# Two attention layers on eight cores: VectorE's roundings of later weights placed in other steps of layer 0

### What is the reference?

```python
qkv = jnp.einsum('oc,bcn->bon', w_qkv, x.reshape(B, C, N)).reshape(B, 3, nh, hd, N)
q, k, v = (qkv[:, 0], qkv[:, 1], qkv[:, 2])
attn = jax.nn.softmax(jnp.einsum('bhdn,bhdm->bhnm', q, k) * hd ** (-0.5), axis=-1)
out = jnp.einsum('bhnm,bhdm->bhdn', attn, v).reshape(B, C, N)
out = jnp.einsum('oc,bcn->bon', w_proj, out).reshape(B, C, H, W)
return group_norm(out) * gamma + beta + x
```

### Which lines change?

Only the table `LOW_SLOTS` changes: five of VectorE's roundings go to a later step (or a later step and another place) and one goes to an earlier step; the number, order and content of all instructions is otherwise the same. ScalarE's steps (`WEIGHT_SETS`) stay. All the moved entries belong to layer 0: to the second and third set (pair 1), the fifth (pair 2) and the sixth (pair 3). In the row of busy times below, the last three columns are the granted clock, the DMA share and GB/s.

```diff
-LOW_SLOTS = (((19, 0), (21, 0), (23, 0), (25, 2)), ((4, 2), (6, 2), (8, 2), (10, 2)), ((22, 1), (23, 2), (25, 2), (26, 2)), ((5, 2), (7, 0), (23, 2), (25, 2)), ((10, 1), (11, 0), (19, 2), (20, 1)), ((8, 2), (11, 2), (12, 2), (13, 2)), ((19, 0), (21, 0), (23, 0), (25, 2)), ((5, 2), (6, 0), (21, 2), (25, 2)))
+LOW_SLOTS = (((19, 0), (21, 0), (23, 0), (25, 2)), ((4, 2), (6, 2), (10, 2), (12, 2)), ((21, 2), (23, 2), (25, 2), (26, 2)), ((5, 2), (7, 0), (23, 2), (25, 2)), ((13, 2), (15, 0), (19, 2), (20, 1)), ((8, 2), (11, 2), (12, 2), (15, 2)), ((19, 0), (21, 0), (23, 0), (25, 2)), ((5, 2), (6, 0), (21, 2), (25, 2)))
```

### What does the profiler show before the change?

The page is one execution under the profiler, slowest core; times in us unless marked ns, Lnnn a source line. Parts: engine busy times, 40 slices in busy tenths (PEclk is TensorE's granted clock), DMA queues, the critical chain, the costliest instruction groups (busy, mean ns, idle before and its releaser), DMA issues.

```text
span 479.7 us, 14807 instructions; the slowest of 8 cores (475.8 to 479.7 us)
## 1 busy us (share of the span) xinstructions
PE 447.1 (93%) x5705; PEld 258.5 (54%) x5705; DVE 313.7 (65%) x470; ACT 345.5 (72%) x444; POOL 335.6 (70%) x312
## 2 busy tenths in 40 slices
PE   6888899999999799999988698999999999999996
PEld 3244357556755466566564243475557545665653
DVE  3788386878787965856687663775575768661043
ACT  4538786988797868994646288679887978788810
POOL 2329867889878968993015568687888788989910
PEclk9899999999999999999999889999999999999999
DMA  7804000000201002000000010000000010000004
GB/s 196 286 10 127 2 1 3 1 3 3 65 6 33 15 1 68 3 2 3 2 0 2 3 42 2 1 2 4 2 2 3 3 40 8 4 3 2 3 34 143
DMA packets 8276, 13.58 MB, mean 28 GB/s; under 512 B 912, under 2 KB 5264, under 8 KB 8208
## 3 DMA queue, kind: packets, MB, share of 16 engines
q1 hardware_dynamic: 8208, 12.63, 8.8%
HBM read 10.50 MB, written 2.10 MB: 26 GB/s over the span
## 4 chain that ended last, share of the span: by engine, by line
PE 74%; DVE 8%; issue 6%; POOL 4%; DMA 2%; ACT 2%; SPq 1%; DVEq 0%; ACTq 0%; POOLq 0%
PE g_bank L644 20%; PE s_bank L736 17%; PE o_bank L765 7%; PE m_bank L657 6%; PE s_bank L678 5%; PE o_bank L769 5%; PE o_bank L767 5%; POOL p_lo L541 4%; DVE maxes L1157 3%; DMA x_f<-x 2%; DVE maxes L1159 2%; PE s_bank L779 2%; PE s_bank L802 1%; PE g_bank L698 1%; PE m_bank L678 1%
## 5 line engine op out<-in xcount | busy, mean ns | idle before, releaser
L541 POOL TENSOR_TENSOR p_lo<-p_f,p_hi 128x512 f16<-128x512 f32 x252 | 293.2, 1195 | 54.3 <-ACT p_hi L1024 53.8
L1157 DVE TENSOR_REDUCE maxes<-m_bank 128x2 f32<-128x1024 f32 x112 | 137.0, 1223 | 65.4 <-PE m_bank L657 64.9
L1021 ACT ACTIVATE p_f<-s_bank 128x1024 f32<-128x1024 f32 x128 | 132.8, 1037 | 49.4 <-PE s_bank L736 46.2
L1024 ACT ACTIVATE p_hi<-s_bank 128x1024 f16<-128x1024 f32 x128 | 132.7, 1037 | 0.0
L765 PEld LDWEIGHTS o_bank<-v,p_hi 128*128 128x128 f16 x960 | 87.4, 97 | 39.0 <-issue 36.1
L765 PE MATMUL o_bank<-v,p_hi 128*128 128x65 f16 x960 | 100.5, 195 | 4.2 <-POOL p_lo L541 3.6
L767 PE MATMUL o_bank<-v,p_hi 128*128 128x64 f16 x960 | 100.0, 193 | 0.0
L769 PE MATMUL o_bank<-v,p_lo 128*128 128x65 f16 x960 | 99.6, 194 | 0.0
L767 PEld LDWEIGHTS o_bank<-v,p_hi 128*128 128x128 f16 x960 | 88.2, 99 | 2.8
L769 PEld LDWEIGHTS o_bank<-v,p_lo 128*128 128x128 f16 x960 | 88.3, 98 | 0.0
L657 PE MATMUL m_bank<-k_hi,q_hi 64*128 64x512 f16 x256 | 53.8, 386 | 13.5 <-DVE maxes L1157 8.6
(11 more groups left out here) (263 smaller groups left out, 762.5 us busy)
## 6 DMA issues: line engine op xcount, KB each, us to landing
w_in<-w_qkv SPq DMA_DIRECT2D x5, 768.0 KB, 5.9
x_f<-x SPq DMA_DIRECT2D x8, 256.0 KB, 7.8
y<-w_proj SPq DMA_DIRECT2D x4, 512.0 KB, 4.1
out<-y SPq DMA_DIRECT2D x7, 256.0 KB, 2.8
y<-w_qkv SPq DMA_DIRECT2D x2, 768.0 KB, 13.1
w_in<-w_qkv SPq DMA_DIRECT2D x4, 192.0 KB, 6.2
q_shift<-shift_rows SPq DMA_DIRECT2D x32, 1.0 KB
out<-y SPq DMA_DIRECT2D x2, 128.0 KB, 2.7
```

The lines of the kernel that those rows point to most:

```text
L541: pool.tensor_tensor(p_lo[:, place(S, h), :], p_f32[:, S % RING, half_cols(h)], p_hi[:, place(S, h), :], ALU.subtract).then_inc(p_rest, 1)
L1021: act.activation(whole, source, ACT.Exp, scale=EXP_SCALE)
L1024: act.activation(high, source, ACT.Exp, scale=EXP_SCALE).then_inc(p_made, 1)
L1157: dve.tensor_reduce(maxes[:, to:other + 1:other - to], m_bank[:, :, :], AX.X, ALU.max).then_inc(max_read, 1)
```

### What were the times without the change?

| | |
|---|---|
| time, median of 3 runs | 480.01 us (479.76 to 480.33) |
| the profiled execution | 481.26 us |
| its span, slowest core (all cores) | 479.7 us (475.8 to 479.7) |
| PE busy | 447.1 us, 93% |
| VectorE busy | 313.7 us, 65% |
| ScalarE busy | 345.5 us, 72% |
| GpSimd busy | 335.6 us, 70% |
| L1106, VectorE's weight roundings of 128x384, 24 of them | 24.1 us |
| L1157, VectorE's reads of maxima, 112 of two banks | 137.0 us |
| chain of waits that ended last, by engine | PE 74%, DVE 8%, issue 6%, POOL 4% |

### Did it help?

Change in run time: -0.32%.

The changed kernel took 478.36 us, the median of 6 runs (477.79 to 478.99), beside 479.86 us for the kernel before on the same chip: 1.5 us less, a ratio of 0.9968 with a 95% interval of 0.9955 to 0.998 (1.0 to 2.2 us). The profiled execution took 478.02 us; the spans of its cores are 474.2 to 476.5 us. Every ratio in this document is taken over fast runs alone, against runs of the kernel before on the same chip, since in a few runs the granted clock of one die fell and the kernel took 500 to 540 us, whichever kernel it was.

The account below looks back on a forecast made before the run. TensorE was taken to pace layer 0's attention steps, stopped by VectorE's maxima reads and GpSimd's p_lo. Pair 2's 0.8, pair 1's 0.2, the clock's 0.2 and nothing for pair 3 gave about 1.2 us off 480.0: 478.8 us, range 477.0 to 480.3.

Parts of the forecast that it names:

- Pair 2, forecast 0.8 us: Layer 0, pair 2: moving one of two roundings (2.67 us together) from before the maxima read removes TensorE's 0.81 us wait.
- Pair 1, forecast 0.2 us: Layer 0, pair 1, 80 to 130 us: of TensorE's 0.3 us of waits for row maxima, 0.2 us comes back.
- The clock, forecast 0.2 us: Behind TensorE's p_lo wait, granted clock 0.62 for 3 us loses 1.1 us of work; 0.2 us comes back on average.
- GpSimd as the end of the long wait: TensorE's later 2.21 us wait is for GpSimd's p_lo; GpSimd starting some 0.8 us earlier ends it that much earlier.
- The feared loss: Roundings just before the key differences delay these and GpSimd's subtraction: adds 1.3 us, less 0.8 gained, about 480.5 us; slower 0.14.

### Why was the prediction right, and where its terms were off?

**What shortened the kernel.** Two reads of row maxima by VectorE ended too late for TensorE, because two weight roundings were queued ahead of each; the change took both out of the one queue and one out of the other. In pair 2 the roundings of together 2.67 us stood ahead of the read; with these two alone moved to later steps, and nothing else changed, they shortened the time between ScalarE's exponentials of steps 38 and 39 from 6.08 to 5.08 us, and the kernel to 0.9974 of its time (0.9964 to 0.9984). In pair 1 the first of two roundings of together 1.98 us was moved one step ahead, alone, and the steps 28 to 29 went from 3.25 to 2.71 us. The second set's move to later steps gave 0.06 us between steps 22 and 23; where these come from was not looked into. Together this is 1.59 us in the steps 0 to 43 of layer 0, beside a measured 1.50 us (479.86 to 478.36 us, interval 1.0 to 2.2 us).

**Pair 2, forecast 0.8 us: right in the mechanism, a little small.** The forecast said that one of the two roundings leaves the queue ahead of the read, about half of 2.67 us and more than the recorded wait of 0.81 us. In fact both left it; with one of them put back, the steps still took 5.09 us, so half was indeed enough. The wait of 0.81 us went, and 0.99 us came back. From the last score matmul to the maxima matmul 1.18 us became 0.22 us, 0.96 us. A recorded wait begins at the end of the matmul before it, but the matmuls of 0.38 us here start 0.22 us apart when nothing holds them, so this wait cost its length and another 0.16 us of lost overlap, 0.97 us. The Trainium skill, "TensorE: Matmul & The Clock Gate", Part 2, says that the drain of one matmul overlaps the fill of the next and gives 215.7 ns as the measured gap for 512 columns; the trace's 0.22 us agrees.

**Pair 1, forecast 0.2 us: three times too small.** 0.60 us came back, 0.54 of it from the third set. The wait that the rows showed was 0.3 us (0.35 us in the timeline), and with the lost overlap of 0.16 us it is 0.51 us. The forecast put it below even its recorded length; it had no reason in the rows for that.

**The clock, forecast 0.2 us: nothing of it can be seen.** The forecast expected back a part of what the low clock costs behind the long wait. There, in step 43, the granted clock falls to 0.50, the level of 1.2 GHz, for some microseconds: on six of eight cores before and on all eight after. Ahead of the fall TensorE was busy for 0.58 of 3 us (160 to 163 us in the changed kernel). What this costs differs from core to core in one execution: from step 43 to 45 it takes 8.54 us where the clock stayed up, and up to 11.24 us. The mean over the cores was 9.78 us before and 10.17 us after; over seven kernels that share the long wait it was 9.78 to 10.17, so 0.39 us can't be told from their scatter. The four of them with the second set's roundings moved lie at 10.02 to 10.17 us and the three without at 9.78 to 9.98; with one profiled execution of each it stays open whether that is chance. The change left the wait as it was, and a gain of 0.2 us from the clock is not there. So the forecast of 1.2 us came near the measured 1.5 us partly because this term stood in for what pair 1 and pair 2 had too little.

**GpSimd as the end of the long wait: wrong.** The prediction read from the profile that TensorE stands 2.21 us for GpSimd's p_lo, and argued that this wait would end earlier because GpSimd would start earlier. GpSimd's idle time ahead of its p_lo did shrink from 2.31 to 1.62 us, and the wait did move along with the steps ahead of it, as forecast, and stayed 2.2 us long. But the matmul there opens a new bank of sums and waits for VectorE's division of the sums before it as well as for p_lo. TensorE goes on 0.36 to 0.37 us after the division's end, before and after the change. A p_lo ends 0.32 to 0.34 us ahead of TensorE too, which is why the profile names it; it is not the one that the matmul needs, which by the code had ended at 132.77 us where TensorE went on at 163.39 us. With the rounding ahead of the division put behind it, and GpSimd's block of eight p_lo as long as before at 10.04 us, the wait was 0.43 us, the profile named the division, the clock stayed at 1.00, and the kernel took 0.9917 of its time (0.9889 to 0.9944). So in all three places VectorE's queue held TensorE. The sum of the forecast did not depend on who ended this wait, as long as it kept its length; that the 0.8 us were not lost again was right for another reason than the one given.

**The feared loss, roundings that make the key differences late: not there.** The way to a slower kernel was that the roundings moved to just ahead of the key differences push these back, for 1.3 us. The steps 39 to 43, which hold the key differences and GpSimd's subtraction of them, took 10.77 us before and after. VectorE still stood idle for 0.76 us between the second rounding and the next read of maxima.

**Rules about steps, and what they are worth.** The moved entries follow two rules: never two roundings in one step, and none beside the key differences. Neither decides. Two roundings together in step 38 took 2.73 us and cost nothing; one alone in step 37, ahead of the read that used to be late, cost nothing either; two together in pair 3, with no read of maxima behind them, never had a price. A rounding put right behind the key differences of step 40 made the kernel faster than the change did, 0.9937 (0.9921 to 0.9952), and the rows show how: the next rounding behind it took 0.57 us instead of 1.51 us, and the division that TensorE waits for came as much earlier. The room ahead of the next result that TensorE asks for decides, not the count in a step.

### What carries over to other kernels?

Price a filler instruction by the slack of the next result behind it in the same queue, read as the time from that result's end to the moment when its reader asks for it; below the slack it is free, and two are as free as one. Take its length from the place where it goes, since that changes with its neighbours on GpSimd: 0.55 to 1.51 us for one and the same rounding here. Add to a recorded TensorE wait the overlap that it breaks (duration less start to start distance of the matmuls around it). Where an instruction waits for several semaphores, the named one need not be the one. A constant distance does not tell either: here, in each of eight kernels, a p_lo ended 0.32 to 0.34 us and the division 0.36 us ahead of TensorE (medians of 8 cores). Read from the code which instruction it asks for and look when that one ended, or move one candidate alone and see whether the wait follows. And put what a waiting engine needs ahead of filler in the same step.

### What did the runs show of the hardware beyond that?

The same rounding on VectorE (128x384, float32 and float16 in, float16 out) takes between 0.55 and 1.51 us, by where it meets GpSimd's subtractions. With one rounding put right behind the key differences of step 40 it took 0.55 us when it began 0.22 us ahead of GpSimd's subtraction for the keys, and that one took 1.34 us instead of 1.16. In the changed kernel, one that began at 158.00 us, just after a p_lo had begun at 157.92 us, lasted 1.51 us, to 0.47 us behind the start of the next p_lo at 159.04 us, and that one took 1.49 us instead of 1.16:

```profile
158.00 1.51 DVE L1106 SCALAR_TENSOR_TENSOR w_lo<-w_in,w_hi 128x384 f16<-128x384 f32 x1
...
157.92 1.18 POOL L541 TENSOR_TENSOR p_lo<-p_f,p_hi 128x512 f16<-128x512 f32 x1
159.04 1.49 POOL L541 TENSOR_TENSOR p_lo<-p_f,p_hi 128x512 f16<-128x512 f32 x1
```

It looks as if one waits until the other is through, and not as if both went slower at once. The Trainium skill, "SBUF — State Buffer", section "SBUF: two separate sides", says that a VectorE instruction with two SBUF inputs and a GpSimd instruction share a port pair under an exclusive lock, held for the whole instruction. These rows agree to within 0.14 us: the rounding's 0.55 us and the 1.10 us left of the p_lo that it met are 1.65 us (1.51 measured), and the next p_lo's 1.16 us and the 0.47 us left of the rounding are 1.63 us (1.49 measured). The move by one step changed the moved rounding from 1.42 to 0.55 us and the next one from 1.51 to 0.57 us, while the third stayed at 1.49 us, and the table of steps does not show that. What sets the phase between the two engines, and where the gap of 0.46 us between reciprocal and division comes from, which vanished once the division stood first, was not tried.
